# A language-model layer on one core: unrolled front, K = 32 float32 scores, gated sums on VectorE

## The chip, the cores and the metric

The kernel runs on one core of a Trainium2 chip. The metric is the device time of one execution in microseconds (us). Engines are TensorE (PE), VectorE (DVE), ScalarE (ACT), GpSimd (POOL) and SyncE (SP); SBUF is the on-chip memory of 128 partitions, PSUM the accumulators that TensorE writes.

## The reference

The input is 8 sequences of 256 bytes. Three stages follow each other.

- **Embedding.** For each token, six hashes (of the next 3 to 8 bytes, in float32, modulo 25000) pick six rows of 128 numbers from a table. Row k is scaled by `sigmoid(gate_k) / n_k`; their mean, and the embedding of the byte, go through a linear layer. Tokens whose n-gram would run over the end of the sequence get nothing from it.
- **Attention.** Layer norm, q, k and v of 8 heads with 16 features. The features go through a second-order Taylor map, so the causal weight of two tokens is a polynomial of their score, 1 + s + s²/2 up to scaling. The weighted sum of v is divided by the sum of weights, and goes through an output layer, added to the stream.
- **Experts.** Layer norm, router logits for 8 experts over all 2048 tokens, softmax over tokens, the top 1024 tokens of each expert, a two-layer network with exact GELU for them, weighted and added.

Everything is computed to near float32 precision: large products are three fp32r matmuls of high and low parts.

## The kernel before, in words

Each engine has its own program written out by hand; semaphores order them, and each engine runs its own list strictly in order. A *front* handles sequences one by one (embedding, attention, layer norm, router); then 16 *units* (8 experts by two halves of 1024 tokens) run on TensorE, with a search for the top tokens on VectorE beside the first of them. All engines share the scheme `front_only`, `body(n)` for n = 0 to 7, `tail_only`: `body(n)` does the attention of sequence n, the start (encode, norm, projections) of n + 1, the end (output, second norm, router) of n - 1, and the gated sums of n + 2. `body(1)` to `body(4)` run as a loop of two bodies on every engine (`Fori`).

GpSimd issues one indirect DMA for each half of a sequence and each n-gram, 12 per sequence, 96 in all (lines 434 and 424), into two buffers (`rows`). From sequence 1 on it first copies the twelve index columns (line 416) and, in its loop, waits until TensorE has used the buffer (`sums_mm`). After the gathers come `low_weights(0)` and `(1)` (lines 449 and 451), four subtractions of 128x512, and the masks of the search.

`sum_rows` on TensorE (line 1069) adds the six rows of a half by six fp32 matmuls, each with a diagonal matrix of gates; the result comes out transposed, and ScalarE copies it (`copy_sums`, line 494). `encode` (lines 1080, 1081) makes h, VectorE its statistics and normalisation (`front_norm`, lines 751 to 767), TensorE turns it (line 1089), ScalarE copies it (line 513), and `project` makes q, k and v.

Scores need the 16 rows of one head at partitions of their own. So ScalarE rounds q and k to a high part (`qk_high`), VectorE makes the low part (`qk_low`, line 784), and `spread` (lines 1115, 1116) multiplies them by 0/1 matrices that put each head on 64 partitions (16 rows high by high, and so on); ScalarE copies each of four groups (`spread_copy`, line 525). `scores` (lines 1129, 1130) then takes two heads, on partitions 0 to 63 and 64 to 127, in one fp32r pass with K = 64. ScalarE squares (line 502), VectorE masks and adds (`weigh`, lines 798 and 803), `attend` (line 1147) multiplies by v, four heads side by side. The end of a sequence is `transpose_o` (line 1155), `divide`, `transpose_y`, `output_project`, `tail_norm`, `transpose_x2` (line 1177), `low_part`, `router`, `maximum`.

Of the kernel before, what the change touches and what calls it, by code (L numbers as in the profile page):

```python
# [23 lines left out]
ALU = mybir.AluOpType  # L24
# [7 lines left out]
P = 128  # L32
# [32 lines left out]
def lm_layer(nc, windows, x_flat, table, gates, byte_emb_t, enc_byte_t, enc_ngram_t, b_enc,  # L65
             wq_t, wk_t, wv_t, wo_t, w_router, w1, b1_t, w2, b2_t, out):
    ctx = ExitStack()
    with ctx:
# [3 lines left out]
        def sem(name):  # L72
# [13 lines left out]
        tail_mask = sb("tail_mask", [P, NG])  # L86
        byte_row = sb("byte_row", [BYTES, 1])
# [26 lines left out]
        index_b = sb("index_b", [P, 2, HALVES * NG], I32)  # L114
        onehot = sb("onehot", [BYTES, SEQ])
        mean_t = sb("mean_t", [P, SEQ])
        stats = sb("stats", [P, 2, HALVES, 6])
# [6 lines left out]
        qk_hi = sb("qk_hi", [P, 2, SEQ], F32R)  # L124
        qk_lo = sb("qk_lo", [P, 2, SEQ], F32R)
# [48 lines left out]
        qk4 = hid_hi[:].rearrange("p f t -> p (f t)")[:, FT * CHUNK:]\  # L174
            .rearrange("p (g i t) -> p g i t", i=2, t=SEQ)

        spread_to = hid_lo[:].rearrange("p f t -> p (f t)")[:, FT * CHUNK:]\
            .rearrange("p (f g c) -> p f g c", f=4, c=P)
# [12 lines left out]
        gate_diag = carve(HALVES * NG * P).rearrange("p (a k t) -> p a k t", a=HALVES, k=NG)  # L191
# [15 lines left out]
        ps_sums = [psum[:, 3, 0:P], psum[:, 0, 0:P]]  # L207
        ps_h = halves(psum[:, 1, 0:SEQ])
        ps_qk = halves(psum[:, 2, :])

        def spread_bank(n, g):

            return 0 if g % 2 and not last_sequence(n) else 2

        def last_sequence(n):
            return isinstance(n, int) and n == BATCH - 1

        def ps_log(n):

            return psum[0:EXPERTS, 2 if last_sequence(n) else 3, 0:SEQ]  # L220

        ps_v = halves(psum[:, 1, SEQ:2 * SEQ])
        ps_y = halves(psum[:, 3, 0:SEQ])
        ps_x2 = psum[:, 3, 0:SEQ]
        ps_o = psum[:, 4, :]
        ps_u = psum[:, 4, :].rearrange("p (x c) -> p x c", c=2 * FEAT)
        ps_yt = psum[:, 4, 0:SEQ]

        def ps_score(h):
            return psum[:, 5 + h % 3, :]  # L230


        SQUARED = {0: -1, 1: 0, 2: -2} | {h: h - 2 for h in range(3, HEADS)}
        ps_table = psum[0:BYTES, 7, 0:D]
# [13 lines left out]
        def sem_set(*names):  # L248
# [6 lines left out]
            "apart", "masks", "pool_chain", "dve_chain", "gate_exp", "diags", "table_mm",  # L255
            "table_ready", "index_ready", "index_copied",

            "search_masks",
            "onehot_ready", "h_mm", "front_chain", "stats_ready",
            "std_ready", "xn_ready", "xt_mm", "xt_ready", "qk_mm", "v_mm", "qk_hi_ready", "qk_lo_ready",  # L260
            "spreads", "spread_mm", "spread_ready",
            "v_ready",
# [14 lines left out]
        sums_mm = [sem(f"sums_mm{a}") for a in range(HALVES)]  # L277
        sums_ready = [sem(f"sums_ready{a}") for a in range(HALVES)]
# [6 lines left out]

        def used(count):

            return not isinstance(count, int) or count > 0


# [14 lines left out]
        LOOPED = (BATCH - 3) // 2  # L305

        def steps(eng, front_only, body, tail_only):
            front_only()
            body(0, 0, 0, True, True, False)
            with eng.Fori(0, LOOPED) as i:  # L310
                body(2 * i + 1, i, 1, True, True, True)
                body(2 * i + 2, i + 1, 0, True, True, True)
            for n in range(2 * LOOPED + 1, BATCH):
                body(n, n // 2, n % 2, n + 2 < BATCH, n + 1 < BATCH, True)
            tail_only()

# [76 lines left out]
        def _(pool):  # L393
# [5 lines left out]
            for k, n in enumerate(NGRAMS):  # L399
                nc.gpsimd.memset(row0[:, :, k], float(VOCAB * k))  # L400
                nc.gpsimd.memset(gate_coef[:, k:k + 1], 1.0 / (n * NG))
            nc.gpsimd.memset(tail_mask[:], 1.0).then_inc(link.sem, 1)
# [7 lines left out]
                                    base=P - NGRAMS[0], pattern=[[-1, NG]], channel_multiplier=-1)  # L410
            nc.gpsimd.iota(marks[:, STEPS, :], pattern=[[1, CANDS + 1]], base=0, channel_multiplier=0)
# [3 lines left out]
            def gather(n, par):  # L415
                nc.gpsimd.tensor_copy(
                    index_b[:, par, :].rearrange("p (a k) -> p a k", a=HALVES),
                    index[:, bass.ds(n * HALVES, HALVES), :]).then_inc(s["index_copied"], 1)
                pool.wait_ge(s["index_copied"], n)
                pool.sem_inc(s["apart"], 1)  # L420
                for a in range(HALVES):
                    for k in range(NG):
                        c = a * NG + k
                        nc.gpsimd.indirect_dma_start(  # L424
                            rows[:, par, c, :], None, table,
                            bass.IndirectOffsetOnAxis(ap=index_b[:, par, c:c + 1], axis=0))\
                            .then_inc(rows_landed[par][a], 16)

# [55 lines left out]
        def _(act):  # L484

            act.sem_inc(s["log_ready"], 1)
# [3 lines left out]
            def copy_sums(n, a):  # L490
                act.wait_ge(sums_mm[a], n + 1)
                if used(n):
                    act.wait_ge(s["h_mm"], n)
                nc.scalar.activation(mean_t[:, a * P:(a + 1) * P], ps_sums[a], ACT.Copy)\  # L494
                    .then_inc(sums_ready[a], 1)

            def square(n, g):
                if used(n * 2):
                    act.wait_ge(s["o_mm"], n * 2)
                for j in range(2):  # L500
                    act.wait_ge(s["s_mm"], n * HEADS + 2 * g + j + 1)
                    nc.scalar.activation(probs[:, g, j, :], ps_score(2 * g + j)[:, 0:3 * P], ACT.Square,  # L502
                                         bias=1.0, scale=0.25).then_inc(s["sq_ready"], 1)
# [5 lines left out]
            def xt_copy(n):  # L509
                act.wait_ge(s["xt_mm"], n + 1)  # L510
                if used(n):
# [3 lines left out]
            def qk_high(n):  # L515
                act.wait_ge(s["qk_mm"], n + 1)
                if used(n):
                    act.wait_ge(s["spread_mm"], 4 * n)
                nc.scalar.activation(qk_hi[:], ps_qk, ACT.Copy).then_inc(s["qk_hi_ready"], 1)

            def spread_copy(n, g):
                act.wait_ge(s["spread_mm"], 4 * n + g + 1)
                if used(n * HEADS):
                    act.wait_ge(s["s_mm"], (n - 1) * HEADS + 2 * g + 2)
# [902 lines left out]
```

## Time and profile before

| | us |
|---|---|
| median of 3 runs | 376.81 (375.47 to 378.03) |
| the profiled execution | 374.34 |
| its span, first to last instruction | 372.6 |
| PE busy | 316.3 (85%) |
| DVE busy | 250.0 (67%) |
| ACT busy | 235.4 (63%) |
| POOL busy | 125.9 (34%) |

Busy times are of the profiled execution. A busy PE is not a PE at its peak, since matmuls overlap and their ends are modelled. Times in the rows below count from the first instruction of the span. A matmul of float32 shows as two instructions, one of fp32r as one.

### The profile page before, as it was taken

To read this page: it belongs to the slowest core of one execution; us is meant where nothing else is said; L and a number is where in the kernel's file an instruction comes from. 1 tells how busy PE (TensorE), PEld (TensorE's weight loads), DVE (VectorE), ACT (ScalarE), POOL (GpSimd) and SP (SyncE) were. 2 spreads that over 40 slices of the span, in tenths; PEclk is the share of its full clock that TensorE was granted. 3 is DMA by queue.
4 is the path that set the end of the run, shared out by engine and by line. 5 is a ranking of instruction groups with operands and counts; after the bars stand their busy time and mean duration, and the time that the engine had idled before them with its cause. 6 is when DMAs were issued, how large, how long until landed. Compare 5 with 4: busy or idle time off the path is not lost.

```text
span 372.6 us, 5498 instructions
## 1 busy us (share of the span) xinstructions
PE 316.3 (85%) x1805; PEld 247.3 (66%) x1805; DVE 250.0 (67%) x654; ACT 235.4 (63%) x346; POOL 125.9 (34%) x152
## 2 busy tenths in 40 slices
PE   1076688997997959776799999999999999999994
PEld 0065576685776746554467777777877877777874
DVE  6913245573857695774268897886456699898893
ACT  1211435563654726559388988979988787877750
POOL 5777777777777791000000310402002030120000
PEclk9996989998999978999889999999999999999999
DMA  5511212121111221000000010100751333300003
GB/s 123 167 49 50 52 49 52 49 52 49 49 49 43 53 82 59 1 2 0 0 0 2 1 58 1 56 1 2 269 246 56 113 113 114 113 0 2 0 1 114
DMA packets 13690, 21.34 MB, mean 57 GB/s; under 512 B 2849, under 2 KB 10018, under 8 KB 12578
## 3 DMA queue, kind: packets, MB, share of 16 engines
q1 hardware_dynamic: 10594, 14.74, 11.9%
q0 software_dynamic: 3072, 6.30, 6.5%
q8 instruction: 13, 0.21, 0.2%
q14 instruction: 11, 0.09, 0.1%
HBM read 19.92 MB, written 1.11 MB: 56 GB/s over the span
## 4 chain that ended last, share of the span: by engine, by line
PE 40%; POOL 21%; issue 15%; DVE 15%; ACT 7%; DMA 1%; POOLq 0%; DVEq 0%; ACTq 0%
POOL arena L424 17%; PE psum L1190 11%; PE psum L1192 10%; PE psum L1191 10%; DVE hid_lo L878 4%; POOL arena L434 3%; ACT hid L609 3%; DVE hits L917 2%; ACT hid_hi L617 2%; DVE arena L798 1%; DVE acc L976 1%; PE psum L1115 1%; PE psum L1147 1%; DVE part L966 1%; PE psum L1069 1%
## 5 line engine op out<-in xcount | busy, mean ns | idle before, releaser
L878 DVE TENSOR_TENSOR hid_lo<-hid,hid_hi 128x1024 fp32r<-128x1024 f32 x64 | 81.2, 1272 | 30.5 <-ACT hid_hi L617 30.1
L424 POOL DMA_INDIRECT arena<-in_table,index_b x84 | 81.6, 971 | 29.1 <-issue 23.5
L609 ACT ACTIVATE hid<-psum,b 128x1024 f32<-128x1024 f32 x64 | 71.2, 1114 | 24.0 <-PE psum L1192 23.7
L617 ACT ACTIVATE hid_hi<-hid 128x1024 fp32r<-128x1024 f32 x64 | 67.7, 1059 | 1.7
L449 POOL TENSOR_TENSOR w_lo<-w_in,w_hi 128x512 fp32r<-128x512 f32 x8 | 12.4, 1550 | 165.9 <-ACT w_hi L555 165.8
L1190 PE MATMUL psum<-hid_hi,w_hi 128*128 128x512 f32 x128 | 52.1, 407 | 3.0 <-DVE hid_lo L878 1.8
L1190 PE MATMUL psum<-x_hi,w_hi 128*128 128x512 f32 x128 | 51.4, 402 | 3.1 <-ACT hid L609 3.1
L1069 PE MATMUL psum<-arena 128*128 128x128 f32 x192 | 30.8, 321 | 23.5 <-DMA arena<-in_table,index_b 12.9
L1192 PE MATMUL psum<-x_lo,w_hi 128*128 128x512 f32 x128 | 50.6, 395 | 0.0
L1191 PE MATMUL psum<-x_hi,w_lo 128*128 128x512 f32 x128 | 50.5, 395 | 0.0
L1192 PE MATMUL psum<-hid_lo,w_hi 128*128 128x512 f32 x128 | 50.2, 392 | 0.0
L1191 PE MATMUL psum<-hid_hi,w_lo 128*128 128x512 f32 x128 | 50.2, 392 | 0.0
L1069 PEld LDWEIGHTS psum<-arena 128*128 128x128 f32 x192 | 28.0, 229 | 26.3 <-issue 20.9
L1190 PEld LDWEIGHTS psum<-hid_hi,w_hi 128*128 128x128 f32 x128 | 24.3, 190 | 12.9 <-issue 5.5
L494 ACT ACTIVATE mean_t<-psum 128x128 f32<-128x128 f32 x16 | 4.4, 278 | 42.0 <-PE psum L1069 42.0
L1190 PEld LDWEIGHTS psum<-x_hi,w_hi 128*128 128x128 f32 x128 | 24.3, 190 | 8.2 <-issue 3.6
L502 ACT ACTIVATE arena<-psum 128x384 f32<-128x384 f32 x64 | 27.7, 486 | 2.0 <-PE psum L1130 1.2
L1192 PEld LDWEIGHTS psum<-x_lo,w_hi 128*128 128x128 f32 x128 | 24.4, 191 | 5.3
L525 ACT ACTIVATE hid_hi<-psum 128x512 fp32r<-128x512 f32 x32 | 18.7, 597 | 14.4 <-PE psum L1116 14.0
L1192 PEld LDWEIGHTS psum<-hid_lo,w_hi 128*128 128x128 f32 x128 | 24.2, 189 | 5.2
L1191 PEld LDWEIGHTS psum<-x_hi,w_lo 128*128 128x128 f32 x128 | 24.4, 190 | 4.8
L1191 PEld LDWEIGHTS psum<-hid_hi,w_lo 128*128 128x128 f32 x128 | 24.3, 190 | 4.4
(171 smaller groups left out, 513.4 us busy)
## 6 DMA issues: line engine op xcount, KB each, us to landing
w_bc<-weights_scratch SPq DMA_DIRECT2D x8, 1024.0 KB, 4.8
w_in<-in_w SPq DMA_DIRECT2D x16, 256.0 KB, 3.1
arena<-in_table,index_b POOLq DMA_INDIRECT x84, 2.6
out<-w_bc SPq DMA_DIRECT2D x4, 256.0 KB, 2.3
w_bc<-in_x_flat SPq DMA_DIRECT2D x1, 512.0 KB, 5.7
arena<-in_table,index POOLq DMA_INDIRECT x12, 3.0
win_i<-in_windows SPq DMA_DIRECT2D x1, 64.0 KB, 1.8
encb<-in_enc_byte_t SPq DMA_DIRECT2D x1, 64.0 KB
```

The source lines that it names most:

```text
L424: nc.gpsimd.indirect_dma_start(rows[:, par, c, :], None, table, bass.IndirectOffsetOnAxis(ap=index_b[:, par, c:c + 1], axis=0))\
L434: nc.gpsimd.indirect_dma_start(rows[:, 0, a * NG + k, :], None, table, bass.IndirectOffsetOnAxis(ap=index[:, a, k:k + 1], axis=0))\
L449: nc.gpsimd.tensor_tensor(w1_lo[:, par, :], w1_in[:, par, :], w1_hi[:, par, :].bitcast(F32), ALU.subtract)
L502: nc.scalar.activation(probs[:, g, j, :], ps_score(2 * g + j)[:, 0:3 * P], ACT.Square, bias=1.0, scale=0.25).then_inc(s["sq_ready"], 1)
L525: nc.scalar.activation(qk4[:, g, :, :], halves(psum[:, spread_bank(n, g), :]), ACT.Copy)\
L609: nc.scalar.activation(hid[:, g % HID_SLOTS, :], ps_hid[g % 2], ACT.Gelu, bias=b1[:, u // PARTS, f:f + 1]).then_inc(s["hid_ready"], 1)
L617: nc.scalar.activation(hid_hi[:, f, :], hid[:, g % HID_SLOTS, :], ACT.Copy)\
L878: V.tensor_tensor(hid_lo[:, f, :], hid[:, g % HID_SLOTS, :], hid_hi[:, f, :].bitcast(F32), ALU.subtract).then_inc(s["low_ready"], 1)
L1069: ins = mm(ps_sums[a], rows[:, par, a * NG + k, :], gate_diag[:, a, k, :], start=k == 0, stop=k == NG - 1)
L1190: mm(o, wh, xh, start=first, stop=False)
L1191: mm(o, wl, xh, start=False, stop=False)
L1192: return mm(o, wh, xl, start=False, stop=last)
```

## The change

- The front is written out for all eight sequences, on every engine; `Fori`, the index copies and the `apart` increments go. A gather reads `index` directly and waits for `mean_ready` of the sequence whose buffer it takes.
- `sum_rows` moves to VectorE: per half one `tensor_scalar` and five `scalar_tensor_tensor` with the gate as scalar of each partition. TensorE turns the result (`transpose_mean`), ScalarE copies 256 columns at once.
- `qk_high`, `qk_low`, `spread` and `spread_copy` go. ScalarE copies q once and k twice, each time multiplied by a mask of even or odd heads (`qk_copies`). `scores` takes 32 partitions (two heads, one of them zero in the masked k) in float32; four calls, on two row groups, write two banks, and one `square` covers both.
- The order of the lists changes, as the bodies show, and banks of PSUM are assigned anew.

```diff
@@ block.gpsimd @@
-            gather(1, 1)
-            with pool.Fori(1, BATCH // 2) as i:
-                for par in range(2):
-                    pool.wait_ge(sums_mm[1], 2 * i + par - 1)
-                    gather(2 * i + par, par)
+            for n in range(1, BATCH):
+                if n >= 2:
+                    pool.wait_ge(s["mean_ready"], n - 1)
+                for a in range(HALVES):
+                    for k in range(NG):
+                        nc.gpsimd.indirect_dma_start(
+                            rows[:, n % 2, a * NG + k, :], None, table,
+                            bass.IndirectOffsetOnAxis(ap=index[:, n * HALVES + a, k:k + 1], axis=0))\
+                            .then_inc(rows_landed[n % 2][a], 16)
@@ block.scalar @@
+            def qk_copies(n):
+                act.wait_ge(s["qk_mm"], n + 1)
+                if n >= 2:
+                    act.wait_ge(s["s_mm"], 4 * (n - 1))
+                nc.scalar.activation(qk[:, n % 2, 0, :], ps_qk[:, 0, :], ACT.Copy).then_inc(s["qk_ready"], 1)
+                for odd in range(2):
+                    nc.scalar.activation(qk[:, n % 2, 1 + odd, :], ps_qk[:, 1, :], ACT.Identity,
+                                         scale=head_mask[:, odd:odd + 1]).then_inc(s["qk_ready"], 1)
@@ block.vector @@
+            def sum_rows(n):
+                chain = Chain("mean_chain", (NG - 1) * n)
+                if n:
+                    dve.wait_ge(s["sums_mm"], n)
+                for k in range(NG):
+                    for a, g in enumerate((gate, gate_tail)):
+                        if k == 0:
+                            dve.wait_ge(rows_landed[n % 2][a], 16 * NG * (n // 2 + 1))
+                            ins = V.tensor_scalar(mean[:, a, :], rows[:, n % 2, a * NG, :], g[:, 0:1], None, ALU.mult)
+                        else:
+                            ins = V.scalar_tensor_tensor(
+                                out=mean[:, a, :], in0=rows[:, n % 2, a * NG + k, :], scalar=g[:, k:k + 1],
+                                in1=mean[:, a, :], op0=ALU.mult, op1=ALU.add)
+                    if k < NG - 1:
+                        ins.then_inc(chain.sem, 1)
+                        dve.wait_ge(chain.sem, chain.next())
+                ins.then_inc(s["mean_ready"], 1)
@@ block.tensor @@
+            def transpose_mean(n):
+                if n:
+                    pe.wait_ge(s["v_ready"], n)
+                pe.wait_ge(s["mean_ready"], n + 1)
+                for a in range(HALVES):
+                    ins = nc.tensor.transpose(ps_sums[:, half(a)], mean[:, a, :], ident[:])
+                ins.then_inc(s["sums_mm"], 1)
             def scores(n, g):
+                pe.wait_ge(s["qk_ready"], 3 * n + 2 + g % 2)
+                if 4 * n + g >= 2:
+                    pe.wait_ge(s["sq_ready"], 4 * n + g - 1)
+                for first in (True, False):
+                    for j in range(2):
+                        r = head_of(g, j) // 2
+                        row = slice(32 * r, 32 * r + 32)
+                        q, k = qk[row, n % 2, 0, :], qk[row, n % 2, 1 + g % 2, :]
+                        bank = psum[:, score_bank(g) + j, :]
+                        if first:
+                            mm(bank.rearrange("p (x q) -> p x q", q=P)[:, 0:3:2, :], k[:, half(0)], q,
+                               start=True, stop=True)
+                        else:
+                            ins = mm(bank[:, P:2 * P], k[:, half(1)], q[:, half(1)], start=True, stop=True)
+                ins.then_inc(s["s_mm"], 1)
...
```

The new order of `body(n)`, where a part with n - 1 or n + 1 stands only if there is such a sequence:

- TensorE: `scores(n, 0)`, `transpose_o(n - 1)`, `scores(n, 1)`, `encode(n + 1)`, `transpose_y(n - 1)`, `scores(n, 2)`, `output_project(n - 1)`, `scores(n, 3)`, `transpose_x(n + 1)`, `attend(n, 0)`, `project(n + 1)` (in body 7 `hidden(0, 0)`), `transpose_x2(n - 1)`, `attend(n, 1)`, `router(n - 1)`, `transpose_mean(n + 2)`.
- VectorE: `divide(n - 1)`, `weigh(n, 0)`, `front_norm(n + 1)`, `weigh(n, 1)`, `maximum(n - 2)`, `onehots(n + 2)`, `weigh(n, 2)`, `tail_moments(n - 1)`, `weigh(n, 3)`, `tail_normalise(n - 1)`, `values(n + 1)`, `low_part(n - 1)`, `sum_rows(n + 2)`.
- ScalarE: `square(n, 0)`, `square(n, 1)`, `root(n + 1)`, `yt_copy(n - 1)`, `square(n, 2)`, `square(n, 3)`, `xt_copy(n + 1)`, `root(n - 1)`, `qk_copies(n + 1)`, `x2_copies(n - 1)`, `o_copy(n)`, `log_copy(n - 1)`, `copy_sums(n + 2)`.

## Rows read from the trace of the kernel before

**Rows 1.** Page, part 4: shares of the span in the chain that ended last

```profile
PE 40%; POOL 21%; issue 15%; DVE 15%; ACT 7%; DMA 1%; POOLq 0%; DVEq 0%; ACTq 0%
POOL arena L424 17%; PE psum L1190 11%; PE psum L1192 10%; PE psum L1191 10%; DVE hid_lo L878 4%; POOL arena L434 3%; ACT hid L609 3%; DVE hits L917 2%; ACT hid_hi L617 2%; DVE arena L798 1%; DVE acc L976 1%; PE psum L1115 1%; PE psum L1147 1%; DVE part L966 1%; PE psum L1069 1%
```

**Rows 2.** Timeline of POOL: start us, duration us, instruction, [idle before and its releaser]

```profile
19.04 0.95 POOL L434 DMA_INDIRECT arena<-in_table,index  x1 [0.31 <-issue]
20.29 0.95 POOL L434 DMA_INDIRECT arena<-in_table,index  x1 [0.30 <-issue]
...
22.25 0.98 POOL L424 DMA_INDIRECT arena<-in_table,index_b  x1 [0.81 <-POOL index_b L416]
...
132.48 0.95 POOL L424 DMA_INDIRECT arena<-in_table,index_b  x1 [0.30 <-issue]
133.45 1.27 POOL L449 TENSOR_TENSOR w_lo<-w_in,w_hi 128x512 fp32r<-128x512 f32 x1
...
137.13 1.25 POOL L451 TENSOR_TENSOR w_lo<-w_in,w_hi 128x512 fp32r<-128x512 f32 x1
```

**Rows 3.** Timeline of PE, same columns, bodies 4 to 7

```profile
120.44 0.38 PE L1177 MATMUL psum<-ident,xn 128*128 128x128 f32 x2
120.75 0.86 PE L1147 MATMUL psum<-arena,v_a 128*32 128x256 f32 x16
121.53 0.39 PE L1115 MATMUL psum<-qk_hi,hid_lo 128*128 128x256 f32 x1
...
123.21 0.39 PE L1129 MATMUL psum<-hid_hi 64*128 64x256 f32 x2
...
123.59 0.66 PE L1155 MATMUL psum<-ident,o_t 128*128 128x128 f32 x4
124.08 0.39 PE L1080 MATMUL psum<-encn,mean_t 128*128 128x128 f32 x2
...
125.65 0.39 PE L1115 MATMUL psum<-qk_hi,hid_lo 128*128 128x256 f32 x1
...
135.12 2.31 PE L1069 MATMUL psum<-arena 128*128 128x128 f32 x12 [2.07 <-DMA arena<-in_table,index_b]
...
143.46 0.39 PE L1129 MATMUL psum<-hid_hi 64*128 64x256 f32 x2
...
157.61 0.39 PE L1129 MATMUL psum<-hid_hi 64*128 64x256 f32 x2
...
166.64 0.86 PE L1147 MATMUL psum<-arena,v_a 128*32 128x256 f32 x16 [0.36 <-DVE arena L803]
```

**Rows 4.** Timeline of DVE, same columns: preparation, body 5, body 6

```profile
11.81 1.29 DVE L719 TENSOR_SCALAR arena<-ident,gate 128x128 f32<-128x128 f32 x6
...
133.33 5.40 DVE L767 TENSOR_SCALAR xn<-h,mv,rstd 128x128 f32<-128x128 f32 x2
...
146.12 0.50 DVE L751 BATCH_NORM_STATS2 stats<-psum 128x6 f32<-128x128 f32 x2 [0.66 <-PE psum L1081]
...
150.82 0.41 DVE L821 TENSOR_TENSOR h<-h,psum 128x256 f32<-128x256 f32 x1
...
153.26 0.60 DVE L767 TENSOR_SCALAR xn<-h,mv,rstd 128x128 f32<-128x128 f32 x2
153.78 0.69 DVE L798 SCALAR_TENSOR_TENSOR arena<-arena,tri 128x512 f32<-128x512 f32 x1
```

**Rows 5.** Groups by line and shape: count | busy us, mean ns | idle before

```profile
L798 DVE SCALAR_TENSOR_TENSOR arena<-arena,tri 128x512 f32<-128x512 f32 x32 | 21.9, 685 | 6.5 <-ACT arena L502 6.2
L966 DVE SCALAR_TENSOR_TENSOR part<-psum,b,w_bc 128x1024 f32<-128x1024 f32 x7 | 9.0, 1280 | 2.7 <-PE psum L1192 2.7
L966 DVE SCALAR_TENSOR_TENSOR part<-psum,b,w_bc 128x512 f32<-128x512 f32 x2 | 1.4, 744 | 0.0
L513 ACT ACTIVATE xn_t<-psum 128x256 f32<-128x256 f32 x8 | 3.2, 394 | 1.7 <-PE psum L1089 1.7
```

**Rows 6.** Stretches of 2 us: length, busy (count) PE, PEld, DVE, ACT, POOL; PEclk; DMA; GB/s

```profile
136.00:138.00 2.00, 1.43 (x7) 1.13 (x6) 2.00 (x1) 0.28 (x1) 2.00 (x2) 0.50 0.32 106
```

More of the change, by code:

```diff
@@ L206, in lm_layer, with score_bank, head_of @@
         ps_xt = psum[:, 0, 0:SEQ]
[L207 to L216, printed above, removed]
-        def ps_log(n):
[L220 to L234, printed above, removed]
+        ps_qk = halves(psum[:, 0, :])
+        ps_sums = psum[:, 1, 0:SEQ]
+        ps_h = halves(psum[:, 1, SEQ:2 * SEQ])
+        ps_v = halves(psum[:, 1, 0:SEQ])
+        ps_y = halves(psum[:, 2, 0:SEQ])
+        ps_x2 = psum[:, 2, 0:SEQ]
+        ps_o = psum[:, 3, :]
+        ps_u = psum[:, 3, :].rearrange("p (x c) -> p x c", c=2 * FEAT)
+        ps_yt = psum[:, 3, 0:SEQ]
+        ps_table = psum[0:BYTES, 7, 0:D]
+        def ps_log(n):
+            return psum[0:EXPERTS, 3 if n == BATCH - 1 else 2, 0:SEQ]
+        def score_bank(g):
+            return 4 + 2 * (g % 2)
+        def head_of(g, j):
+            return 4 * (g // 2) + g % 2 + 2 * j
         ps_hid = [psum[:, 2 * pair:2 * pair + 2, :].rearrange("p b t -> p (b t)") for pair in (0, 3)]
@@ L300, in next, with steps @@
                 return self.n
-        LOOPED = (BATCH - 3) // 2
-        def steps(eng, front_only, body, tail_only):
+        def steps(front_only, body, tail_only):
             front_only()
[L309 to L314, printed above, removed]
+            for n in range(BATCH):
+                body(n)
             tail_only()
@@ L848, in front_only, with body @@
                 onehots(1)
-                qk_low(0)
                 values(0)
-            def body(n, u, par, sums, front, tail):
-                if tail:
+                sum_rows(1)
+            def body(n):
+                chain = Chain("tail_chain", 4 * (n - 1))
+                if n:
                     divide(n - 1)
-                if front:
+                weigh(n, 0)
+                if n + 1 < BATCH:
                     front_norm(n + 1)
-                weigh(n, 0)
                 weigh(n, 1)
-                if sums:
+                if n >= 2:
+                    maximum(n - 2)
+                if n + 2 < BATCH:
                     onehots(n + 2)
                 weigh(n, 2)
-                if tail:
-                    tail_norm(n - 1)
+                if n:
+                    tail_moments(n - 1, chain)
                 weigh(n, 3)
-                if front:
-                    qk_low(n + 1)
-                if tail:
+                if n:
+                    tail_normalise(n - 1, chain)
+                if n + 1 < BATCH:
+                    values(n + 1)
+                if n:
                     low_part(n - 1)
-                if front:
-                    values(n + 1)
-                if tail and not last_sequence(n):
-                    maximum(n - 1)
+                if n + 2 < BATCH:
+                    sum_rows(n + 2)
             def low_hidden(u, f):
@@ L1229, in front_only @@
             def front_only():
-                for a in range(HALVES):
-                    sum_rows(0, 0, 0, a)
+                transpose_mean(0)
                 pe.wait_ge(s["table_ready"], 1)
```

305 lines of the change are left out of this document (97 added, 208 removed).

## Prediction

> **What bounds the kernel now.** I read the chain of waits first. TensorE has 40% of it and GpSimd 21%; nearly all of GpSimd's share is line 424, the gathers in the loop [rows 1]. The chain thus has two stretches: a front that follows the gathers, and expert layers that follow TensorE. The change touches only the front, so I looked for what paces a sequence there.
>
> GpSimd's timeline shows a gather every 1.25 us, and 0.71 us more where a new sequence begins (22.25 instead of 20.29 + 1.25), where the index copy and the loop stand. From the last gather of sequence 0 to that of sequence 7 it is 112.19 us, 16.03 per sequence [rows 2]. TensorE waits for them: the last sums (sequence 7) start at 135.12, 2.64 us after the last gather was issued and after 2.07 us of idleness [rows 2, 3].
>
> With the gathers over, a sequence costs less. `scores` of sequence 6 start at 143.46 and of sequence 7 at 157.61: 14.15 us, in which VectorE works almost without a break from 146.12 on [rows 3, 4]. So the loop hides about 2 us per sequence behind the gathers. One stretch is worse: at 133.33 VectorE's `xn` takes 5.40 us where the like one at 153.26 takes 0.60; it ends just as GpSimd's four subtractions of `low_weights` (133.45 to about 138.4) end [rows 2, 4].
>
> **What the change does to the parts.**
>
> *Gathers.* The copy and the loop's wait go: 0.71 us seven times, 5.0 us. They pay only while gathers are the bound. The new wait on `mean_ready` is for sums two sequences back; behind it on GpSimd's queue stand only gathers and `low_weights`, and SyncE's queue is not touched.
>
> *Sums.* Twelve fp32 matmul calls per sequence leave TensorE, where they lay partly in its idle time, and twelve VectorE instructions come, at the end of the VectorE list of a sequence. TensorE's turn of the mean waits for them, and `scores` of the next sequence, the turning of o and everything else stand behind that turn in TensorE's order. So this work is on the path, and the next sequence starts when it ends. Price: six `tensor_scalar` of 128x128 in a row take 1.29 at 11.81, 0.21 each [rows 4]; `scalar_tensor_tensor` with a per-partition scalar takes 1.280 for 1024 columns and 0.744 for 512, so about 0.34 for 128 by that line [rows 5]. A pair is 0.27 + 0.34 plus some 0.03 for the semaphore (estimates), five pairs 3.2, with the first pair 3.75 us. Bounds: all at 0.21, 2.6; all at 0.37, 4.4.
>
> *Scores.* The spread matmuls and copies go, and `qk_low`. Instead there are K = 32 fp32 calls, two passes each. Today a group of two heads takes 0.38 (123.21 to 123.59) in one pass [rows 3]; two passes at half rate make that 1.52, the upper bound. The attend block, fp32 with tiles side by side and the same 256 + 128 columns on each, takes 0.78 (120.75 to 121.53) for four tiles [rows 3]: the lower bound. I take 0.95, nearer to attend, which is also two-pass fp32. The Trainium skill ("TensorE: Matmul & The Clock Gate", part 3) says matmuls of different row groups run at once, 3.07 times for four of K = 32; for two that would at best halve 1.52, some 0.76, and shorten the body below by 0.4, while by the rows alone it stays at 0.95.
>
> *The body of one sequence*, from the end of one `sum_rows` to the end of the next:
> - TensorE: turn of the mean 0.31 (120.44 to 120.75), two score groups 1.9, turn of o 0.49, encode 1.57 [rows 3], some 0.2 until VectorE's statistics start: 4.5. `divide` and the first `weigh` lie inside it.
> - VectorE from the statistics to the second normalisation: today 146.12 to 153.78 is 7.66 [rows 4], with three `weigh` as in the new order. Maximum and one-hots, 256 columns each, add some 0.65 (an estimate under the 0.48 that the slope of line 966 gives for one, since starts overlap); the wait for the root, now behind the last `weigh`, and the `apart` increments fall out, perhaps 0.7: 7.6. Bounds 7.3 and 8.3.
> - Turn of xn2 0.31, attend 0.78 [rows 3], some 0.2 of latency: 1.3. `values` waits for this attend.
> - `values` and `low_part`, 256 columns each: 0.75 by the slope of line 966 [rows 5].
> - `sum_rows` 3.75.
>
> Sum 17.9 us; with all lower bounds 16.1, with all upper ones 20.4. That is above the 15.0 of twelve bare gathers and the 16.03 of today. VectorE becomes the bound, and the 5.0 us saved on GpSimd are spent waiting. ScalarE loses four 512-column copies; its three new ones, 256 columns at 0.394 each [rows 5], I count at nothing: they run beside VectorE's last `weigh` and normalisation, and `scores` come only after the sums. Were that cover gone, they would cost 1.2 us a body.
>
> *The stall at `low_weights`.* Gathers of sequence 7 start when `sum_rows(5)` ends and take 15 us, so the subtractions then meet `sum_rows(6)`. Today it cost 5.40 less 0.60 [rows 4]; from 0 to 4.9 (133.45 to 137.13 plus one more, [rows 2]); I take 3.
>
> *Sum.* Rows of sequence 2 land at 20.29 + 24 x 1.25 + 2.64 = 52.9, `sum_rows(2)` ends at 56.7 (later if body 0 starts on a slow TensorE). Five bodies of 17.9 and the stall: 149.2. Body 6 has no sums: 4.5 + 7.6 + 1.3 + 0.75, with the router and without one-hots some 14.5; body 7 to the end of attend 9.8 (today 157.61 to 166.64 + 0.86, 9.9 [rows 3]). Attend of sequence 7 ends at 173.5 instead of 167.5: 6.0 us later. What follows is unchanged, and every microsecond of that date goes into the end. The profiled execution, 374.34 us (span 372.6), becomes 380.3; it is 2.5 below the median of the runs shown, 376.81, so the forecast is **382.8 us**.
>
> **Rivals.**
>
> *The gathers stay the bound (faster).* It decides at a body below 15.0 us. Then the last gather starts 5.0 earlier, at 127.5, its sums end near 133.9, and with 24.3 to the end of attend and up to 3 of stall the date is 158 to 161: 6 to 9 us faster, 368 to 371. For it: 14.15 today, and less on TensorE. Against: today's 14.15 has no sums on VectorE, and they are on the path. Chance 0.12.
>
> *A shorter body, 16.0 to 16.7.* The sum breaks even where 56.7 + 5 T + 3 = 143.2, at T = 16.7. Sums at 2.6 and scores at 0.78 give 16.4. This ends between 4 us faster and no change, 373 to 377. Chance 0.18.
>
> *TensorE at its lower clock in each body.* After the router TensorE has nothing until the sums end, some 2.5 us, longer than the 2.07 of today ahead of 135.12, after which its granted clock was 0.50, the 1.2 GHz level, in 136 to 138 [rows 3, 6]. At half speed the 4.3 us of matmuls that open a body would take up to 2 us more: T near 19.5, 391 us. Against: 2.5 us is not far above 2.07, and TensorE turns and multiplies a little in the stretch before. Chance 0.14.
>
> *The sums wait for the gathers.* The Trainium skill ("SBUF — State Buffer", Who interferes with whom) says a VectorE instruction with two SBUF inputs contends with a GpSimd instruction that reads SBUF, and that whoever starts first holds the port for its whole instruction. The sums have two SBUF inputs each. As a mechanism here: if each of five pairs waited for one gather in flight, about 0.95 us, a body would take 4.7 more, 22.6, and the kernel about 406. Against: line 798 has two SBUF inputs, runs beside gathers in most sequences, and takes 0.685 on average, as it does at 153.78 (0.69), where GpSimd is idle [rows 4, 5]. So the trace does not bear that out for gathers. Chance 0.02. A change that does nothing on the path, say with body and gathers even at 16: 0.02, no change.
>
> **How the numbers follow.** The forecast case (T from 16.7 to 18.8) has 0.52 and gives 377 to 387. About 1%, 3.8 us, is what a measurement can tell from no change (the runs shown lie between 375.47 and 378.03). Faster by more: 0.12 and a rest of the shorter body, 0.15. Within: the rest of that body 0.15, the lower end of the forecast case 0.11, the even one 0.02: 0.28. Slower: 0.57. Range 374 to 391: it leaves out the gather-bound case, the waiting for gathers and the upper part of the slow clock, some 0.2 together. The forecast case alone has 377 to 387.
>
> **What would show it.** After the change GpSimd should have gaps of 2 to 3 us ahead of the gathers of late sequences, waiting for VectorE's `mean`; VectorE's twelve sum instructions should take near 3.75 us, and `scores` should repeat every 17 to 19 us between bodies 1 and 5. A score group should take 0.8 to 1.5. If gathers still follow each other at 1.25 without gaps to the end, I am wrong about the bound; if attend of sequence 7 ends before 167, about the sign.

## The result, and the profile after

The changed kernel takes 420.65 us (median of four runs, 420.04 to 422.74), beside 376.14 (374.08 to 378.03) for the kernel before on the same chip: 1.119 times as long, 95% interval 1.113 to 1.126. Forecast were 382.8 us. The profiled execution has a span of 421.0 us; the span before was 372.6, so between these two executions the change cost 48.4 (44.5 by the medians). Of the traces read below one, of e8_low, is of an execution slower than the rest of its kernel (374.3 us; the other four took 366.6 to 368.8), and nothing is concluded from it.

The page of the changed kernel: busy time of TensorE, its granted clock in 40 slices of 10.5 us, and the chain that ended last.

```profile
PE 344.3 (82%) x1629; PEld 252.0 (60%) x1629; DVE 266.7 (63%) x715; ACT 219.8 (52%) x290; POOL 125.7 (30%) x148
...
PEclk9999985655556555565898699999999999999999
...
PE 62%; DVE 18%; issue 7%; ACT 6%; POOL 5%; DMA 1%; DVEq 0%; ACTq 0%
```

GpSimd's 21% of the chain [rows 1] is down to 5%: the gathers no longer pace the front, as forecast. TensorE has 62% instead of 40%, though it executes 176 matmuls fewer (1629 instead of 1805), and it is busy 28 us longer. The clock line says why: from the seventh slice to the nineteenth it is near half. In stretches of 4 us (columns: length, busy time and count of PE, PEld, DVE, ACT, POOL, then PEclk, DMA share, GB/s), one body and the sums on either side:

```profile
104.00:108.00 4.00, 0.69 (x6) 0.12 (x2) 3.60 (x12) 0.97 (x2) 0.00 (x0) 0.89 0.00 0
108.00:112.00 4.00, 3.22 (x15) 2.19 (x16) 0.61 (x2) 1.19 (x2) 2.49 (x3) 0.50 0.13 32
112.00:116.00 4.00, 4.00 (x16) 2.93 (x16) 1.65 (x5) 0.81 (x1) 3.09 (x4) 0.50 0.22 54
116.00:120.00 4.00, 4.00 (x18) 2.83 (x20) 3.31 (x13) 1.29 (x3) 3.09 (x4) 0.50 0.20 49
120.00:124.00 4.00, 4.00 (x27) 2.39 (x28) 3.86 (x14) 1.18 (x3) 3.09 (x4) 0.50 0.17 46
124.00:128.00 4.00, 3.98 (x26) 2.62 (x24) 0.03 (x1) 1.77 (x5) 0.26 (x1) 0.55 0.08 19
128.00:132.00 4.00, 0.59 (x2) 0.12 (x2) 3.69 (x13) 0.97 (x2) 0.00 (x0) 0.87 0.00 0
```

What [rows 6] show for one stretch now holds in bodies 1 to 6: the granted clock is 0.50, the 1.2 GHz level, from the start of a body to its last few microseconds, and near 0.9 only where TensorE idles behind VectorE's sums (0.69 and 0.59 busy of 4.00). The full clock comes back when a body is almost over, behind the attend and the projection, whose matmuls read 128 rows, and is spent on the wait. Ahead of its first fall, at 59 us, the clock line reads 1.00, but from 42 to 55 us the durations are those of the lower level (a score group's matmuls 1.22 and 0.64 us from 42.23 on, 1.23 and 0.64 from 109.37 on), so body 0 was slow too. The same body on TensorE, to be held against [rows 3] (start, duration, instruction, [idle before and its releaser]):

```profile
108.78 0.66 PE L1010 MATMUL psum<-ident,mean 128*128 128x128 f32 x2 [3.04 <-DVE mean L688]
109.37 1.23 PE L1049 MATMUL psum<-qk 32*128 32x256 f32 x4
110.38 0.64 PE L1052 MATMUL psum<-qk 32*128 32x128 f32 x4
110.95 1.11 PE L1077 MATMUL psum<-ident,o_t 128*128 128x128 f32 x4
...
123.46 1.22 PE L1031 MATMUL psum<-xn_t,wq 128*128 128x256 f32 x2
...
126.18 0.64 PE L1098 MATMUL psum<-ident,xn 128*128 128x128 f32 x2
126.75 1.24 PE L1069 MATMUL psum<-arena,v_a 128*32 128x256 f32 x16
129.03 0.59 PE L1107 MATMUL psum<-xn_t,wr 128*8 128x256 f32 x2 [1.05 <-DVE x_lo L780]
132.67 0.66 PE L1010 MATMUL psum<-ident,mean 128*128 128x128 f32 x2 [3.05 <-DVE mean L688]
```

From turn to turn 23.89 us. A score group takes 1.58 (109.37 to 110.95), the turn of o 1.04 to the next start (0.49 in [rows 3]). VectorE, to be held against [rows 4], waits in between:

```profile
104.91 0.28 DVE L686 TENSOR_SCALAR mean<-arena,gate 128x128 f32<-128x128 f32 x1
...
108.29 0.35 DVE L688 SCALAR_TENSOR_TENSOR mean<-arena,gate_tail,mean 128x128 f32<-128x128 f32 x1
112.10 0.17 DVE L758 TENSOR_SCALAR den<-psum 128x16 f32<-128x16 f32 x1 [3.47 <-PE psum L1077]
...
116.58 0.50 DVE L705 BATCH_NORM_STATS2 stats<-psum 128x6 f32<-128x128 f32 x2 [2.76 <-PE psum L1018]
...
123.43 0.60 DVE L720 TENSOR_SCALAR xn<-h,mv,rstd 128x128 f32<-128x128 f32 x2
128.13 0.42 DVE L740 COPY v_a<-psum 128x256 f32<-128x256 f32 x1 [4.10 <-PE psum L1069]
...
147.32 5.88 DVE L720 TENSOR_SCALAR xn<-h,mv,rstd 128x128 f32<-128x128 f32 x2
```

The sums take 3.73 us (104.91 to 108.64); the three waits for TensorE come to 10.3 us a body. GpSimd, to be held against [rows 2], waits for the sums too: 8.52 us ahead of the gathers of a sequence, where there were 0.81 behind the index copy.

```profile
108.90 0.94 POOL L403 DMA_INDIRECT arena<-in_table,index  x1 [8.52 <-DVE mean L688]
```

### The profile page after: what moved, and what is told of

Read it like the earlier page. It is cut to its first block, busy times and chain, and to the rows that moved or that the text cites. A ratio compares the mean times of both kernels' runs of the same rounds, so it can differ in the third digit from the quotient of the medians.

```text
span 421.0 us, 4844 instructions
## 1 busy us (share of the span) xinstructions
PE 344.3 (82%) x1629; PEld 252.0 (60%) x1629; DVE 266.7 (63%) x715; ACT 219.8 (52%) x290; POOL 125.7 (30%) x148
## 4 chain that ended last, share of the span: by engine, by line
PE 62%; DVE 18%; issue 7%; ACT 6%; POOL 5%; DMA 1%; DVEq 0%; ACTq 0%
PE psum L1111 11%; PE psum L1113 10%; PE psum L1112 10%; PE psum L1049 7%; DVE mean L688 5%; PE psum L1069 4%; ACT hid L557 3%; PE psum L1052 3%; POOL arena L394 3%; DVE hid_lo L825 3%; POOL arena L403 3%; PE psum L1017 2%; PE psum L1018 2%; ACT hid_hi L565 2%; DVE xn L720 2%
## 5 line engine op out<-in xcount | busy, mean ns | idle before, releaser
L403 POOL DMA_INDIRECT arena<-in_table,index x84 | 82.9, 987 | 44.1 <-issue 24.7
L557 ACT ACTIVATE hid<-psum,b 128x1024 f32<-128x1024 f32 x64 | 71.2, 1114 | 25.4 <-PE psum L1113 25.1
L462 ACT ACTIVATE arena<-psum 128x768 f32<-128x768 f32 x32 | 26.0, 811 | 39.4 <-PE psum L1052 39.4
L1010 PE MATMUL psum<-ident,mean 128*128 128x128 f32 x16 | 5.3, 436 | 40.8 <-DVE mean L688 40.8
L1049 PE MATMUL psum<-qk 32*128 32x256 f32 x128 | 36.8, 669 | 0.0
L1010 PEld LDWEIGHTS psum<-ident,mean 128*128 128x128 f32 x16 | 2.3, 203 | 44.5 <-issue 27.1
L747 DVE SCALAR_TENSOR_TENSOR arena<-arena,tri 128x512 f32<-128x512 f32 x32 | 21.8, 683 | 4.3 <-ACT arena L462 4.2
```

The source lines that it names most:

```text
L403: nc.gpsimd.indirect_dma_start(rows[:, n % 2, a * NG + k, :], None, table, bass.IndirectOffsetOnAxis(ap=index[:, n * HALVES + a, k:k + 1], ...
L462: nc.scalar.activation(probs[:, g, :, :], psum[:, score_bank(g):score_bank(g) + 2, 0:3 * P], ACT.Square, bias=1.0, scale=0.25).then_inc(s[ ...
L557: nc.scalar.activation(hid[:, g % HID_SLOTS, :], ps_hid[g % 2], ACT.Gelu, bias=b1[:, u // PARTS, f:f + 1]).then_inc(s["hid_ready"], 1)
L747: V.scalar_tensor_tensor(out=d, in0=d, scalar=1.0, in1=tri[:].rearrange("p a q -> p (a q)").unsqueeze(1).to_broadcast([P, 2, 2 * P]), op0= ...
L1049: mm(bank.rearrange("p (x q) -> p x q", q=P)[:, 0:3:2, :], k[:, half(0)], q, start=True, stop=True)
```

## The experiments

Twelve kernels ran, each beside the kernel before on its chip (medians 375.5, 375.7 and 373.7 us in the three groups). An experiment without an interval in the table is one execution. In the profile of each I read when ScalarE copies the turned mean; the differences are the bodies' periods.

| kernel | median us | times before (95%) | periods of bodies 1 to 5, us |
|---|---|---|---|
| before | | | 15.9, 16.1, 16.3, 16.1, 16.8 |
| changed | 420.65 | 1.119 | 23.9, 23.9, 23.9, 27.4*, 23.9 |
| e1_fill | 401.6 | | 21.6, 17.7, 18.5, 23.8*, 22.5 |
| e5_one_term | 381.5 | | 18.5, 14.9, 19.7, 15.5, 22.2* |
| e2_k128 | 396.1 | | 19.3, 20.2, 20.7, 25.1*, 19.6 |
| e3_pe_sums | 380.2 | 1.013 (1.006 to 1.020) | 16.8, 18.4, 17.3, 17.1, 22.6* |
| e6_k32_serial | 455.8 | | 28.0, 27.4, 27.4, 28.6*, 28.8 |
| e7_fill_all | 398.7 | | 22.5, 17.7, 20.0, 23.5*, 24.1 |
| e9_dve_early | 381.9 | | 20.3, 15.3, 19.7, 15.6, 21.0* |
| e12_wake | 423.2 | | 26.0, 21.2, 25.9, 27.7*, 21.2 |
| e8_split | 378.2 | 1.012 (1.005 to 1.020) | 16.8, 15.7, 15.5, 15.5, 22.3* |
| e8_low | 368.3 | 0.979 (0.975 to 0.983) | not compared |
| e10_late | 368.6 | 0.989 (0.980 to 0.997) | 16.2, 15.5, 17.3, 14.7, 15.6 |
| e11_late_fill | 367.7 | 0.986 (0.979 to 0.993) | 14.7, 17.3, 14.7, 14.8, 14.7 |

(* with VectorE's stall beside `low_weights`.)

**e1_fill: TensorE kept at work during the sums.**

```diff
                 if n:
                     router(n - 1)
                 if n + 2 < BATCH:
+                    fill(n, 10)   # ten unread matmuls w1_hi 128x128 by 512 columns
                     transpose_mean(n + 2)
```

> The changed kernel with ten extra matmuls of 128x128 by 512 columns, whose results nobody reads, put on TensorE between the router's matmul and the turn of the mean in six bodies (n = 0 to 5), so that TensorE works while VectorE makes the sums (in the changed kernel it idles 3.05 us there, ahead of each turn of the mean). Theory A (the idle stretch at the sums is what holds the clock down for the next body): granted clock near 1.0 in the bodies, a body of about 18 us as predicted in place of the 23.9 measured, some 375 to 385 us in all. Theory B (the K = 32 scores and the small turns hold the clock down whatever stands ahead of them): clock still near 0.50 from the scores on, 23 to 24 us a body, 418 to 425 us. Theory C (the gap drops the clock, and the first half of the body can't raise it again): as A here, since the gap is gone.

Measured 401.6, between the theories, and the periods say how: two bodies at 17.68 and 18.5 us, the others at 21.6 and more. The fast one, on ScalarE and VectorE:

```profile
83.60 0.38 ACT L456 ACTIVATE mean_t<-psum 128x256 f32<-128x256 f32 x1 [3.10 <-PE psum L1010]
...
101.28 0.38 ACT L456 ACTIVATE mean_t<-psum 128x256 f32<-128x256 f32 x1 [3.08 <-PE psum L1010]
```

```profile
87.56 0.50 DVE L705 BATCH_NORM_STATS2 stats<-psum 128x6 f32<-128x128 f32 x2 [0.73 <-PE psum L1024]
...
94.27 0.60 DVE L720 TENSOR_SCALAR xn<-h,mv,rstd 128x128 f32<-128x128 f32 x2
96.29 0.42 DVE L740 COPY v_a<-psum 128x256 f32<-128x256 f32 x1 [1.42 <-PE psum L1075]
...
96.97 0.28 DVE L686 TENSOR_SCALAR mean<-arena,gate 128x128 f32<-128x128 f32 x1
...
100.34 0.35 DVE L688 SCALAR_TENSOR_TENSOR mean<-arena,gate_tail,mean 128x128 f32<-128x128 f32 x1
```

Stretches of the same run; the first lies in body 1 (21.6 us), the others in this one:

```profile
64.00:68.00 4.00, 4.00 (x16) 2.62 (x12) 1.65 (x5) 0.81 (x1) 2.94 (x4) 0.50 0.20 49
...
84.00:88.00 4.00, 4.00 (x30) 2.87 (x30) 2.16 (x7) 1.62 (x2) 3.05 (x4) 1.00 0.22 53
88.00:92.00 4.00, 3.55 (x39) 2.42 (x38) 3.88 (x15) 2.37 (x5) 3.12 (x3) 1.00 0.20 53
```

With the clock at 1.00 the body of the changed kernel takes what was forecast, 17.7 instead of 17.9. But the clock still falls, and a body in which it has fallen stays at 0.50 until its attend and projection (64 to 76 us in body 1). Body 1 lost it behind the 1.88 us that TensorE waited for the sums in spite of the fill, body 5 behind the stall. Body 4 was entered at 1.00 and lost it in mid-body, behind a wait of 0.44 us:

```profile
125.37 1.22 PE L1098 MATMUL psum<-wo,y_t 128*128 128x128 f32 x4 [0.44 <-ACT y_t L506]
```

So filling the gap is not enough.

**e5_one_term: the gap shrunk.** `for k in range(NG)` becomes `range(1)` in `sum_rows`.

> The changed kernel with the gated sum cut to its first term: five of the six terms, ten of the twelve VectorE instructions of a sequence, are left out; the gathers, the turn and all else stay. VectorE's 3.73 us becomes about 0.6, so TensorE's idle stretch ahead of the turn shrinks from 3.05 us to about 0.3. Theory A: the clock stays near 1.0, the body is about 14.6 us by VectorE's and TensorE's chain, then bound by the gathers at 15.0 to 15.3, some 365 to 375 us in all. Theory B: clock near 0.50 with the scores, a body of about 20.5 us (23.9 less 3.1), near 400 us.

Measured 381.5, between again. The periods alternate: in a body at full clock (14.9, 15.5) TensorE is done with the projection before VectorE has made `xn`, and waits for VectorE twice at its end (busy 1.79 of 4.00 us in 84 to 88, clock 0.98):

```profile
85.17 0.44 PE L1095 MATMUL psum<-ident,xn 128*128 128x128 f32 x2 [1.45 <-DVE xn L717]
...
87.44 0.62 PE L1104 MATMUL psum<-xn_t,wr 128*8 128x256 f32 x2 [1.04 <-DVE x_lo L777]
```

Behind these waits the next body runs at 0.50 (88 to 104). In it the projection covers the first wait, only the second is left (1.06 us at 107.42), and the clock is 1.00 again from 105 on.

**e2_k128 and e6_k32_serial: what the scores read.**

```diff
-                        row = slice(32 * r, 32 * r + 32)
+                        row = slice(0, P)     # e2_k128
+                        row = slice(0, 32)    # e6_k32_serial
```

> The changed kernel with the scores' matmuls reading all 128 partitions of q and masked k in place of the 32 of one pair of heads (each score then adds up several heads: that part of the computation is changed, its instructions are as many and as wide). Sums and turn stay on VectorE and TensorE as in the changed kernel. Theory B (K = 32 gives the clock too little): the clock comes back to 1.0 within the scores, a body falls from 23.9 to 19 or 20 us, 385 to 395 us in all, although four matmuls that now run beside each other no longer can. Theory A or C with the gap alone deciding: clock still near 0.50 through scores, 24 to 28 us a body, 420 to 445 us.

> The changed kernel with all eight heads' scores read from the first 32 partitions of q and masked k, so that no two of their matmuls sit on different rows of the array (the scores are those of other heads: that part of the computation is changed; K = 32, and the number and width of the matmuls, are as in the changed kernel). It tells apart why the clock came back within the scores when they read 128 partitions (394.4 us profiled, granted clock 0.70 to 1.00 from the scores on, though the idle stretch ahead of the turn was the same). If K is what counts, the clock stays near 0.50 through the scores here too, and a body takes 24 to 28 us, 421 to 445 us in all. If it came back only because the matmuls no longer ran beside each other, it comes back here as well: a body near 20 us, 390 to 400 us.

e2 gives 396.1, just above B's range and far from A's, with the gap of 3.05 us still ahead of the turn. Its clock, in stretches of 1 us, where the turn starts at 97.63 and the first score group at 98.08:

```profile
97.00:98.00 1.00, 0.37 (x2) 0.41 (x3) 0.48 (x2) 0.00 (x0) 0.69 (x2) 0.50 0.27 57
...
101.00:102.00 1.00, 1.00 (x6) 0.91 (x5) 0.23 (x2) 0.76 (x1) 0.86 (x1) 0.50 0.27 70
102.00:103.00 1.00, 1.00 (x6) 0.86 (x5) 0.96 (x3) 0.00 (x0) 0.69 (x2) 0.81 0.19 49
103.00:104.00 1.00, 1.00 (x9) 0.76 (x7) 0.47 (x2) 0.49 (x1) 0.70 (x2) 1.00 0.06 16
```

e6 has as many matmuls, one after another like e2's, but with K = 32, and the clock stays down (a body of 27.4 us):

```profile
124.00:128.00 4.00, 4.00 (x14) 3.06 (x13) 1.66 (x5) 0.81 (x1) 3.09 (x4) 0.50 0.25 60
128.00:132.00 4.00, 4.00 (x15) 2.87 (x13) 0.19 (x1) 0.81 (x1) 3.09 (x4) 0.50 0.21 50
132.00:136.00 4.00, 4.00 (x14) 3.06 (x12) 3.32 (x13) 1.13 (x3) 3.09 (x4) 0.50 0.25 49
```

So the gap drops the clock in both, and K decides whether the scores bring it back. e6 came out at 455.8, above my 445: a group of two heads on the same rows takes 2.86 at this clock and 1.58 beside each other, 1.3 us more four times a body. Of the 33.0 us by which its span exceeds the changed kernel's, 17.3 come in bodies 1 to 5 (27.4 to 28.8 us, about the top of my range) and 15.7 outside them, where my total was short. The Trainium skill ("TensorE: Matmul & The Clock Gate", Part 3) has matmuls of different row groups run at once; the ratio of 1.81 for two agrees.

**e7_fill_all: both waits filled.**

```diff
                 if n:
+                    fill_mid(n, 8)   # eight unread matmuls of 256 columns
                     transpose_x2(n - 1)
 ...
+                    fill(n, 12)
                     transpose_mean(n + 2)
```

> The changed kernel with unread matmuls in both of TensorE's idle stretches of a body: twelve of 512 columns (it was ten in the first such run) between the router and the turn of the mean, and eight of 256 columns between the projection and the turn of xn2, where TensorE waits 1.45 us for VectorE. Theory now: each idle stretch of over a microsecond can drop the clock, and the K = 32 scores keep it where it is but don't raise it, so the first such run was fast in the bodies it entered at clock 1.00 (17.68 us from one turn to the next) and slow in the others (21.6 to 23.8 us). Then here the clock stays near 1.0 in bodies 1 to 6, each of 17.7 to 18.5 us, 383 to 392 us in all. If the K = 32 scores lower the clock by themselves, bodies of 21 us and more stay, 398 us or more.

398.7, in the rival's range: the theory as I had put it missed, and so did its account of e1, whose bodies 1 and 4 were both entered at 1.00. Body 1 lost the clock behind a wait of 1.41 us for VectorE's sums at the end of body 0, which the fill did not cover; body 5 behind the stall; and body 3, entered at 1.00, lost it in mid-body behind a wait of 0.36 us:

```profile
61.33 0.41 PE L1010 MATMUL psum<-ident,mean 128*128 128x128 f32 x2 [1.41 <-DVE mean L688]
...
106.76 0.39 PE L1063 MATMUL psum<-qk 32*128 32x128 f32 x4
107.51 1.03 PE L1103 MATMUL psum<-wo,y_t 128*128 128x128 f32 x4 [0.36 <-ACT y_t L506]
108.47 0.80 PE L1060 MATMUL psum<-qk 32*128 32x256 f32 x2
```

```profile
106.00:107.00 1.00, 1.00 (x10) 0.73 (x9) 0.93 (x6) 0.02 (x1) 0.69 (x2) 1.00 0.07 21
107.00:108.00 1.00, 0.64 (x7) 0.50 (x4) 0.95 (x4) 1.00 (x3) 0.70 (x2) 0.87 0.28 66
108.00:109.00 1.00, 1.00 (x5) 0.75 (x6) 1.00 (x4) 0.15 (x1) 0.86 (x1) 0.50 0.24 66
```

The fast body of e1 had the same wait at 89.10 and kept its clock. Counted over the traces of the changed kernel and the experiments, this wait for `y_t`, 0.36 to 0.49 us, stands 53 times at full clock, and the clock was 0.50 within a microsecond behind 7 of them (e8_low not counted). So the K = 32 stretch does not only fail to raise the clock, it can lose it behind a wait this short; when it does, I can't tell.

**e9_dve_early: the same sums, elsewhere in VectorE's list.**

```diff
+                if n and n + 2 < BATCH:
+                    sum_part(n + 2, 0)      # terms 0 to 2
                 if n:
                     divide(n - 1)
 ...
                     tail_normalise(n - 1, chain)
+                if n and n + 2 < BATCH:
+                    sum_part(n + 2, 1)      # terms 3 to 5
                 if n + 1 < BATCH:
                     values(n + 1)
 ...
-                if n + 2 < BATCH:
+                if not n:
                     sum_rows(n + 2)
```

> The changed kernel with VectorE's sums moved, not lessened: from body 1 on, three of the six terms at the head of a body (before the division, where VectorE waits about 2 us) and three before the values' copy (where it waits 1.4 us); the gathers are issued term by term, so that the first three terms of both halves land first. The sums then end before TensorE's last steps of the body, and TensorE has no wait of 3 us ahead of the turn. If the gap is what costs, the period falls from 23.9 us to between 15 and 17 us, near the gathers' 15.0, apart from bodies whose wait for landing rows drops the clock (18 to 20 us): 372 to 392 us in all. If VectorE's added 3.7 us cost as much wherever they stand, 400 us or more.

381.9, in the expected range: 39 us less with not one VectorE instruction fewer. It alternates as e5 does (15.3 and 20.3). What I had put the slow bodies down to does not show: behind the fast body at 80 to 95 us TensorE has waited 1.45 us for `xn` and 1.36 for `x_lo`, both VectorE's, and not for rows. The turn of the mean (line 1019) has no wait of its own:

```profile
93.80 0.68 PE L1116 MATMUL psum<-xn_t,wr 128*8 128x256 f32 x2 [1.36 <-DVE x_lo L785]
94.41 0.69 PE L1019 MATMUL psum<-ident,mean 128*128 128x128 f32 x2
```

**e12_wake: dense work behind the gap.** `fill(n - 1, 8)` stands ahead of `scores(n, 0)`.

> The changed kernel with eight unread matmuls (128x128 by 512 columns) at the head of bodies 1 to 6, behind the turn of the mean and ahead of the K = 32 scores; the idle stretch of 3 us ahead of the turn stays, and so do the scores. It asks whether dense work alone brings the clock back after the gap. If so: the clock is near 0.50 during the eight matmuls (8 x 0.43 = 3.4 us, the half-clock duration), then near 1.0 for the rest, and a body takes 17.7 + 3.4, some 21 us, in place of 23.9, about 403 us in all. If the K = 32 scores bring it down again by themselves, as in two bodies of earlier runs where the clock fell behind a wait of only 0.4 us, bodies of 23 to 27 us and 420 to 440 us.

423.2, in the rival's range. But the clock does not fall again there, it never rises: in body 1 (26.0 us) it is 0.50 through the 3.76 us of the eight matmuls and on to 80 us, as in body 3:

```profile
61.38 3.76 PE L1017 MATMUL psum<-w_hi 128*128 128x512 f32 x8
```

```profile
76.00:80.00 4.00, 4.00 (x28) 2.34 (x27) 3.36 (x13) 1.18 (x3) 3.23 (x3) 0.50 0.15 42
```

In bodies 2, 4 and 5 it is back within the matmuls or just behind them, and the period is 21.2 as expected (27.7 with the stall, in body 4). Dense work of this length brings it back sometimes; what decides stays open.

**e3_pe_sums, e8_split, e8_low, e10_late, e11_late_fill: on the way to a version that is faster than both.** e3 puts the sums back on TensorE where the turn of the mean stands. e8_split splits them and puts each half where TensorE waited:

```diff
+                if n + 2 < BATCH:
+                    sum_half(n + 2, 0)
                 if n:
                     transpose_x2(n - 1)
                 attend(n, 1)
+                if n + 2 < BATCH:
+                    sum_half(n + 2, 1)
                 if n:
                     router(n - 1)
```

e8_low, e10 and e11 also make the low parts of the first two experts' weights on VectorE (bodies 0 and 1, or 5 and 6); e11 adds twelve unread matmuls in body 0.

> The changed kernel with the gated sums put back on TensorE as float32 matmuls with the gate's diagonals, at the place of the turn of the mean; the front without loops and the K = 32 scores with masked k stay. VectorE has no sums and TensorE no idle stretch for them. Theory A: clock near 0.95 to 1.0, the body is bound by the gathers again (15.0 to 15.3 us a sequence), 362 to 372 us in all, ratio to the kernel before 0.96 to 0.99. Theory B: clock near 0.5 to 0.6 from the scores on, the sums' matmuls twice as long, 20 us or more a body, 395 us or more.

> The changed kernel with the gated sums on TensorE, as in the run with 380.2 us, but each half where TensorE waited: half 0 between the projection and the turn of xn2 (wait of 1.54 us there), half 1 between the second attend and the router (1.04 us); and the low parts of the first two experts' weights are made on VectorE in bodies 0 and 1 instead of on GpSimd after the last gather, where VectorE stood still for some 5 us. Theory: the body goes from 17.2 to 17.4 us down to the gathers' 15.0 to 15.8, and the stall of 4 to 5 us goes: 364 to 372 us, ratio to the kernel before 0.97 to 0.99. Rival: waits for rows that land drop the clock, which the K = 32 scores don't raise: bodies of 17 us and more, 374 to 382 us.

> The run with 368.3 us without its second edit: sums on TensorE in its two waits, but the low parts of the first two experts' weights on GpSimd after the last gather, as in the kernel before and the changed one. It separates the two edits. If the stall of VectorE during them (some 5 us) is on the path: 371 to 375 us, 3 to 6 us more than with the second edit. If the early loads of the next weights, which the second edit brought into the gathers (52 to 56 us, 180 GB/s), cost as much as the stall: 366 to 370 us.

> As the run with 368.3 us, but VectorE makes the low parts of the first two experts' weights in bodies 5 and 6 in place of bodies 0 and 1, behind the last gather, so that the loads of the next weights that wait for them no longer meet the gathers (TensorE waited 4.2 us for rows at 50 us there, and the clock was 0.50 from 56 to 72 us). Theory: sums of sequence 2 end near 56 us and the clock comes through body 1 better: 363 to 367 us, ratio to the kernel before 0.965 to 0.977. Rival: the wait at 50 us is the gathers' own, and the clock falls there as before: 367 to 370 us.

> As the run above, with twelve unread matmuls on TensorE in body 0 alone, ahead of the second half of the sums, where it waits for rows to land. Theory (that wait drops the clock, and the K = 32 scores of body 1 can't raise it): body 1 runs at clock 1.0, some 15 us in place of 17 to 21, and 2 to 5 us less than the run above, unless the gathers take them back: 360 to 366 us. Rival (the sums' own matmuls, 128 rows wide, raise the clock anyway): no difference to the run above within 1 us.

e3 missed: the clock is 1.00 in most stretches, but 24 matmuls at the end of a body take 2.94 us there, the body 16.8 to 17.3 (18.4 in body 2, where the clock fell behind a wait of 0.44 us), and that, not the gathers, is the bound. In e8_split they fit into the waits, and bodies 2 to 4 take 15.5 to 15.7. Yet it is no faster than before, and above its range of 371 to 375: the body with the stall takes 22.3, where the kernel before, which has a stall too, takes 16.8. The stall is dearer than its own length:

```profile
135.97 0.69 PE L1114 MATMUL psum<-ident,xn 128*128 128x128 f32 x2 [5.19 <-DVE xn L726]
```

TensorE waits 5.19 us for VectorE's `xn`, and behind it the clock is 0.50 (136 to 140). Without the stall e10 is 9.6 us faster (368.6 instead of 378.2); I had expected 3 to 6. On VectorE the two subtractions of an expert take 1.4 us (132.90 to 134.28). e8_low, e10 and e11 can't be told apart: 367.7 to 368.6, all 1 to 2% faster than the kernel before, with intervals that end below 1. e8_low met its range; e10 and e11 missed their ranges, by 1.6 and 1.7 us, and their times are those of their rivals. The trace of e10 does not back its rival: TensorE waits only 0.69 us for rows, up to 54.40, and body 1 runs at 1.00. With that, e11 had nothing left to win there, as its rival says. Each still has one body at 17.3, in which the clock fell to 0.50 behind a wait of 0.44 us for `y_t`. Whether the early loads of e8_low cost anything stays open.

## Why the prediction was wrong

The sign was right, the size was not. The failed step is TensorE's clock in the body: the sum took every TensorE term at full clock, 4.5 us for the opening and 1.3 from the normalisation to the values, and left the lower clock to the third rival, with 0.14 and "up to 2 us more" in the opening alone. Measured were 7.94 and 4.10, at a granted clock of 0.50.

- **Gathers.** They left the bound, as forecast. Their waits ahead of late sequences are 8.5 us where I named 2 to 3, because the body was longer.
- **Sums.** 3.75 forecast, 3.73 measured, and on the path. The rival with the shared port fell: in e1 gathers at 96.85 and 98.10 run beside the sums, which take 3.72 there. The rule on two SBUF inputs in the Trainium skill ("SBUF — State Buffer", Who interferes with whom) is thus not seen between sums and gathers. What waited was a `tensor_scalar` beside GpSimd's four subtractions: `xn`, 5.88 us, in the changed kernel, and the first instruction of the sums, 4.91 us, in e1. The same section names `tensor_scalar` among what can contend with GpSimd, and these rows agree.
- **Scores.** 0.95 a group; 0.85 at full clock (e1, 84.93 to 85.78), between the trace's value and the 0.76 by the Trainium skill; 1.58 at half clock, above my upper bound of 1.52.
- **Body.** In e1's fast body, in the order of the forecast: opening 4.55 (4.5 forecast), statistics to normalisation 7.31 (7.6), to the values 1.42 (1.3), values and low part 0.68 (0.75), sums 3.72 (3.75): 17.68 (17.9). In the changed kernel: 7.94, 7.45, 4.10, 0.67, 3.73, together 23.89. The 6.2 us between the two bodies are two terms: 3.4 in the opening and 2.7 where projection and attend stand ahead of the values. Nothing else moved by more than 0.14.
- **Stall.** 3 forecast; the body with it is 3.5 longer.
- **Sum.** Attend of sequence 7 ends at 214.45 instead of 173.5, 40.9 later. Of these, 4.7 are there by the first copy of the mean in the loop (61.70 instead of 57.0; body 0 was slow), 30.4 come in five bodies (122.9 instead of 92.5), 5.8 in the last two.

The rival named the right cause and mis-sized it. I priced only the 4.3 us of matmuls that open a body, at "up to 2 us" where half speed doubles them, and left the rest at full clock, because the kernel before comes back from such drops soon (0.58 in 88 to 92, 1.00 in the next 4 us; 0.50 from 136 to 142 around [rows 6], and 1.00 from 144 on). I did not ask what brings it back. There, matmuls follow that read all 128 rows (the spread q and k, the sums); the change takes out just these and puts K = 32 in their place. e2 against e6 shows that for the scores the rows read decide; that the kernel before owes its return to the spread and the sums is argued from this, not shown. And the argument that a wait of 2.5 us is not far above 2.07 spoke for the rival: behind 2.07 the clock had already fallen.

The Trainium skill ("TensorE: Matmul & The Clock Gate", Part 1) says that the lower level is the default and that the array's activity releases the throttle. The rows agree in part: where the clock rose, TensorE had been at work. But at 112 to 124 TensorE is busy without a break and has 0.50, and here the measurement decides: being busy is not enough.

Left open: when a K = 32 stretch at full clock loses it (7 of 53 short waits), and when eight dense matmuls bring it back (e12). The scores of the kernel before together with VectorE's sums were not tried.

## What to carry to other kernels

Where a change opens a wait on TensorE's path, price it at both clock levels, and look for what raises the clock again behind it: if the same change takes the matmuls over 128 rows out of that place, count the whole stretch at half speed. Work that one engine does for another belongs where that engine waits, not at the end of its list: the same sums cost 39 us less in its earlier waits. And a body can alternate between a fast and a slow round where one engine, at full clock, outruns the one that feeds it and waits (TensorE and VectorE in e5 and e9), so read every period, not the mean.

## What the runs showed of the hardware

- A TensorE without a break in its work can hold the lower clock: busy 12.0 of 12.0 us at 0.50 in e6, 124 to 136, with matmuls over 32 rows and a few turns and encodes.
- At full clock a wait of 0.36 us in such a stretch was followed by 0.50 within a microsecond (e7); the like wait in e1 was not. Of 53 such waits of 0.36 to 0.49 us 7 were.
- A `tensor_scalar` on VectorE took 4.91 us (the first of e1's sums, at 134.46) beside four subtractions in a row on GpSimd (134.03 to 139.00), and 0.28 us without them; twelve sum instructions beside gathers took 3.72 us, and 3.73 without.
